# A chunk's denominators inverted in three parts, between segments of edge work

**Profile.** The page is one execution under the profiler, slowest core; times in us unless marked ns, Lnnn a source line. Parts: engine busy times, 40 slices in busy tenths (PEclk is TensorE's granted clock), DMA queues, the critical chain, the costliest instruction groups (busy, mean ns, idle before and its releaser), DMA issues.

```text
span 1794.7 us, 24470 instructions
## 1 busy us (share of the span) xinstructions
PE 1339.2 (75%) x5630; PEld 1043.3 (58%) x5631; DVE 828.4 (46%) x2765; ACT 377.5 (21%) x594; POOL 882.5 (49%) x922
## 2 busy tenths in 40 slices
PE   4778788878889954287067887777879983399996
PEld 3657567656667743176045555566667772176674
DVE  7974565555545575021412224665565443023314
ACT  3422222122210051032322120000000041224331
POOL 2137777777777601300577777776667302301011
PEclk8989899989999955587568898898889985699998
DMA  8523333333343300586434343343233102524320
GB/s 309 221 69 116 105 118 117 103 118 104 104 135 103 87 1 18 162 251 216 136 120 134 120 134 119 118 118 104 86 91 104 56 1 98 173 73 134 111 82 22
DMA packets 103888, 205.99 MB, mean 115 GB/s; under 512 B 18560, under 2 KB 66127, under 8 KB 102812
## 3 DMA queue, kind: packets, MB, share of 16 engines
q0 software_dynamic: 42768, 115.15, 21.6%
q1 hardware_dynamic: 61068, 90.26, 15.0%
HBM read 161.04 MB, written 45.86 MB: 115 GB/s over the span
## 4 chain that ended last, share of the span: by engine, by line
PE 61%; DVE 16%; issue 7%; ACT 4%; POOL 4%; DVEq 3%; SPq 2%; DMA 2%; POOLq 0%; ACTq 0%
PE ps L1438 26%; PE ps L1622 6%; PE ps L1611 6%; PE ps L1420 4%; PE ps L1327 2%; DVE TE L1104 2%; POOL slots L529 2%; DVE Wk L1002 2%; PE ps L1520 2%; PE ps L1554 2%; DVE m L999 2%; PE ps L1353 2%; PE ps L1321 2%; PE ps L1534 1%; POOL ring L536 1%
## 5 line engine op out<-in xcount | busy, mean ns | idle before, releaser
L504 POOL DMA_INDIRECT ring<-table,src x784 | 752.5, 960 | 271.4 <-issue 249.3
L1438 PE MATMUL ps<-ring,oh 128*128 x2336 | 583.4, 407 | 107.5 <-DVE oh L933 93.9
L1438 PEld LDWEIGHTS ps<-ring,oh 128*128 128x128 f32 x2336 | 466.1, 204 | 219.8 <-issue 149.0
L933 DVE TENSOR_SCALAR oh<-iota,dst 128x128 f32 x1168 | 258.9, 308 | 351.3 <-PE ps L1438 252.3
L546 POOL DMA_INDIRECT out_dram<-Wk,oidx x32 | 31.5, 985 | 209.9 <-DVEq L1275 188.4
L1622 PE MATMUL ps<-ring,acc 128*128 128x256 f32 (+1 forms) x512 | 112.7, 381 | 0.8 <-ACT acc L801 0.8
L1611 PE MATMUL ps<-xT,ring 128*128 128x489 f32 x256 | 108.7, 584 | 1.1 <-issue 1.1
L1622 PEld LDWEIGHTS ps<-ring,acc 128*128 128x128 f32 (+1 forms) x512 | 94.4, 186 | 17.2 <-ACT acc L801 1.5
L1321 PE MATMUL ps<-ident,XN 128*128 128x128 f32 x200 | 35.9, 346 | 91.1 <-ACT XN L592 58.7
L1257 DVE TENSOR_TENSOR Wk<-ps,lng 128x768 f32<-128x768 f32 x7 | 6.7, 958 | 192.7 <-PE ps L1622 192.7
L1321 PEld LDWEIGHTS ps<-ident,XN 128*128 128x128 f32 x200 | 32.1, 187 | 92.1 <-issue 66.3
(11 more groups left out here) (301 smaller groups left out, 1754.6 us busy)
## 6 DMA issues: line engine op xcount, KB each, us to landing
ring<-w_dram SPq DMA_DIRECT2D x16, 1024.0 KB, 7.2
ring<-table,src POOLq DMA_INDIRECT x784, 2.8
slots<-acc SPq DMA_DIRECT2D x4, 1792.0 KB, 8.2
xT<-xnT_d SPq DMA_DIRECT2D x10, 640.0 KB, 4.6
ring<-ew_dram SPq DMA_DIRECT2D x32, 192.5 KB, 2.7
acc<-ew_dram SPq DMA_DIRECT2D x24, 192.5 KB, 2.7
xnT_d<-xT SPq DMA_DIRECT2D x7, 640.0 KB, 3.9
slots<-acc SPq DMA_DIRECT2D x4, 1040.0 KB, 10.7
```

What stands on the lines that cost most here:

```text
L504: gp.indirect_dma_start(ring4[:, g % R, j, 0:D], None, table[L], bass.IndirectOffsetOnAxis(ap=src[:, t:t + 1], axis=0)).then_inc(slot_in[g ...
L933: i = v.tensor_scalar(oh[:, j, :], iota[:, bass.ds(w128, P)], dst[:, bass.ds(g4 + j, 1)], None, ALU.is_equal)
L1438: i = mm(ps[:, bass.ds(((n + n0) % 2) * B + 6 * B, AP_)], oh[:, j, :], ring[:, bass.ds((g % R) * (GT * AP_) + j * AP_, AP_)], start=j == 0 ...
```

**Starting point.**

| what | before |
| --- | --- |
| time, median of 3 runs (lowest to highest) | 1796.41 us (1795.48 to 1797.03) |
| the profiled execution's own time | 1796.49 us |
| its span | 1794.7 us |
| TensorE matmuls busy, whole span | 1339.2 us (75%) |
| VectorE busy, whole span | 828.4 us (46%) |
| GpSimd busy, whole span | 882.5 us (49%) |
| 1094 to 1320 us (query phase): TensorE busy, granted clock | 171.40 of 226 us, 0.86 |
| 1320 to 1420 us (last segment): TensorE busy, granted clock | 99.24 of 100 us, 1.00 |

**Computes.**

```python
# edges (self loops added): a sum over the incoming edges of each node
msg = x[row] * norm[:, None]
agg = jax.ops.segment_sum(msg, col, num_segments=N)
return agg @ W.T + b
...
# linear attention, 8 heads
q = jax.nn.elu(q) + 1.0
k = jax.nn.elu(k) + 1.0
k_sum = k.sum(axis=2)
D_inv = 1.0 / jnp.maximum(jnp.einsum('bhnd,bhd->bhn', q, k_sum), 1e-06)
context = jnp.einsum('bhnd,bhne->bhde', k, v)
attn = jnp.einsum('bhnd,bhde->bhne', q, context) * D_inv[..., None]
out = attn.transpose(0, 2, 1, 3).reshape(B, N, C)
out = jnp.einsum('bnc,oc->bno', out, Wproj) + bproj
```

**Modification.** The one inversion of 1280 columns becomes three of 427, 427 and 426 columns, the first after the segment it followed before, the others after the next two segments. The product with the projection is issued on TensorE after the chunk's last segment, where before two segments followed it; on VectorE the bias and the product are added to the rows at the chunk's end.

```diff
                     else:
-                        ch.loop(c, 3)
+                        ch.loop(c, 7)
+                        thirds = (0, 427, 854, KD * CN)
+
+                        def inverse(k):
+                            q = slice(thirds[k], thirds[k + 1])
+                            do(v.tensor_scalar(flat(ex)[:, q], ps[:, q], 1e-6, None, ALU.max))
+                            do(v.reciprocal(flat(ex)[:, q], flat(ex)[:, q]))
+                            return v.tensor_tensor(QT[:, q], QT[:, q], flat(ex)[:, q], ALU.mult)
+
                         segment(L, c * parts + at0, n0, 1, 2)
                         held("b_den_in_psum", c + 1)
-                        do(v.tensor_scalar(flat(ex), ps[:, 0:KD * CN], 1e-6, None, ALU.max))
-                        do(v.reciprocal(flat(ex), flat(ex)))
-                        for j in range(CT):
-                            q = slice(j * D, (j + 1) * D)
-                            i = v.tensor_tensor(QT[:, q], QT[:, q], flat(ex)[:, q], ALU.mult)
-                        i.then_inc(S["b_q_scaled"], 1)
+                        inverse(0)
+                        segment(L, c * parts + at0, n0, 2, 3)
+                        inverse(1)
+                        segment(L, c * parts + at0, n0, 3, 4)
+                        inverse(2).then_inc(S["b_q_scaled"], 1)
                         for j in range(CT):
                             i = v.tensor_tensor(rows(c, j), rows(c, j), brow[:, 0, :], ALU.add)
                         do(i)
-                        segment(L, c * parts + at0, n0, 2, 3)
                         held("b_y_in_psum", c + (NC + 1))
                         v.tensor_tensor(rows(c), rows(c), ps[:, 3 * B:3 * B + CT * D].rearrange("p (j f) -> p j f", f=D), ALU.add).then_inc(S["b_y_read"], 1)
-                        segment(L, c * parts + at0, n0, 3, 4)
                 ch.end(NC)
...
-                        segment(L, c * parts + at0, n0, 1, 2)
+                        segment(L, c * parts + at0, n0, 1, 4)
                         held("b_q_scaled", c + 2)
                         held("b_y_read", v5(L, c))
                         for j in range(CT):
...
                         i.then_inc(S["b_y_in_psum"], 1)
-                    segment(L, c * parts + at0, n0, (5, 2)[L], (7, 4)[L])
+                    if L == 0:
+                        segment(L, c * parts + at0, n0, 5, 7)
```

**Estimate beforehand.** TensorE was taken as pace-maker of the second layer's query phase, stopped once a chunk by VectorE's inversion (46.3 us in all). Chunk losses plus the fifth chunk's uncovered end were summed to about 8 us slower: 1804 us, range 1792 to 1816.

**Effect.** The edit hardly moved the run time (+0.39%).

| what | before | changed |
| --- | --- | --- |
| time, median of 7 runs (lowest to highest) | 1796.41 us (1794.05 to 1797.68) | 1803.24 us (1799.92 to 1806.96) |
| ratio, 95% interval | | 1.0039 [1.0026, 1.0051] |
| the profiled execution's own time, its span | 1796.49 us, 1794.7 us | 1806.96 us, 1805.2 us |

The changed kernel is 6.8 us slower. The execution that was profiled is the slowest of its seven, so its span shows more than the median does; a second profile of the same kernel is among the experiments. From the page after: the engines' busy time and the costliest group of TensorE (busy time, mean ns of one record; idle time before them and what ended most of it).

The account below looks back on a forecast made before the run.

Parts of the forecast that it names:

- A part's price: Query phase, each third of the inversion: 4.2 us on VectorE, about 6.9 us until TensorE restarts, gap some 4.5 us.
- The slow pair: Behind each of a chunk's two gaps a pair of tiles can take 6.47 us, against 3.74 us after 0.94 us.
- The sum over the chunks: Chunks with a segment of two pairs then one lose about 3 us each, those with one then two about 1 us.
- The fifth chunk: Last third, product and its addition stand uncovered behind the long last segment: 1 to 3 us more.
- The other side: Rival: shorter gaps leave TensorE at full speed, thirds hide behind a pair; 3 us a chunk gained, 1782 us; faster 0.19.

**Why the prediction was right, and where it was off.**

**The main cause.** The change moves TensorE's wait instead of removing it, and the new waits leave TensorE at the lower clock where the pairs and the next stage need it. Ahead of the product and of the pairs TensorE waited 48.2 us in the query phase before; it waits 44.1 us in the changed kernel, 37.1 us of them ahead of pairs. From the first query product to the next stage's last router product TensorE was busy 12.5 us longer with the same matmuls (12.0 us in a second profile of the changed kernel), while its idle time fell only by 3.5 to 4 us: 8 to 9 us lost in that stretch, 6.8 us (ratio 1.0039 [1.0026, 1.0051]) in the time. With idle matmuls put into the waits behind the first two parts the first four chunks went from 183.7 us back to the 180.75 us of before; with such matmuls in the last wait behind the fifth chunk, the start of the next stage went from 68.8 and 66.9 us back to 64.0 us, against 64.2 us before. What neither filling takes away is the fifth chunk's bare end: with it that stretch is 0.8 to 2.5 us longer than before in four profiles, and 0.5 us shorter in a fifth.

**The time.** 1804 us were forecast, in a range of 1792 to 1816, with slower as the likeliest outcome; 1803.24 us were measured. The forecast's terms do not add up to its 8 us: twice 3 us and twice 1 us for the first four chunks and 1 to 3 us for the fifth chunk's end make 9 to 11 us. That the time came out so close is in part luck, as the errors below show.

**A part's price, right.** The forecast put 4.2 us on a third of the inversion, 2.05 us on entering a segment and 0.83 us on the first half of its one-hots, and gave 6.9 us in all (they add up to 7.1 us); from the work TensorE has left it put a wait of some 4.5 us behind a part and 2 us ahead of the product. The third took 4.3 us (1205.99 to 1210.31), TensorE went on 7.3 us after its start, and the waits behind the first part were 3.7 to 5.0 us, those ahead of the product 2.3 to 2.4 us in three chunks and none in two. Two slips in the sum offset each other: the 2.05 us run from the start of the multiplication, so its 0.6 us are counted twice, and from the first one-hot's start TensorE needed 1.39 us and not 0.83. Behind the second part the wait was 4.7 to 5.0 us only in the two chunks with a segment of two pairs and then one; in the other three it was 1.0 to 1.6 us, because VectorE was already at the second part while TensorE still did its one slow pair.

**The slow pair, right in kind.** A pair behind a wait was forecast at about 6.5 us against 3.74 us, from a row of the same layer. Seven pairs took 5.3 to 6.7 us (two of them estimated from rows that hold two pairs); in one such pair the mean granted clock was 0.61, nearer the 1.2 GHz than the 2.4 GHz level, behind a wait of 4.96 us, and it was 1.00 in the pairs after. The Trainium skill, in "TensorE: Matmul & The Clock Gate", section "HAM oscillation — how this bites in real kernels", describes the same for a kernel that waits for a DMA between its bursts of matmuls: TensorE's clock falls in each wait, and every burst starts cold. This trace agrees for the waits of 3.7 to 5.0 us behind a part, each of which had a slow pair behind it; behind waits of 2.3 to 2.4 us the product was slow in one chunk (6.24 us) and not in two (4.55 and 4.56 us).

**The sum over the chunks, too high.** The step that failed is "the chunks with a segment of two pairs and then one lose about 3 us each, those with one and then two about 1 us". Two of the first kind lost 0.2 and 2.0 us, two of the second 0.25 and 0.5 us: 2.95 us for four chunks where some 8 us stood. The slow pair was charged in full, but a part of it runs while VectorE inverts the next third, when TensorE would wait anyway: with the waits behind the parts filled, the pairs of these chunks took 13.0 us less (85.3 in place of 98.4 us), and the chunks only 3.0 us less. And in the first chunk the pairs behind a wait took 5.3 us and not 6.5.

**The fifth chunk, right in the main, but not its echo.** 1 to 3 us were forecast for the third, the product and its addition standing bare behind the last segment; 1.4 us were measured, and 2.3 us in a second profile. From the last pair to the next stage's first transposes 9.7 us passed in place of 1.1 us, and most of this came back through a fifth chunk without the long wait in its middle. What was not in the sum at all is the start of the next stage, 4.6 us longer in one profile and 2.7 us in the other: after waits in a row its first product took 7.6 and 7.2 us in place of 4.6 us. In three other kernels with such an end (only the fifth chunk changed; the inversion left whole; the waits behind the parts filled) it was 1.0 to 1.1 us longer. With the fifth chunk alone left as it was, the loss was 3.6 us; with that chunk alone changed, 6.2 us; the whole change beside them, 9.7 us. So by the medians the fifth chunk's end with the next stage's start weighs more than the four chunks, where the forecast had it the other way round; the intervals of the two losses (2.0 to 6.3 us, 3.6 to 9.7 us) overlap, so the order is likely and not shown. In the two profiles of the changed kernel the two errors, of about 5 us up and 3 to 5 us down, cancelled.

**The other side, excluded.** That the shorter waits would leave TensorE at full speed and the thirds hide behind a pair was priced at 3 us gained a chunk. Even with the waits behind the parts filled, and every pair behind them at 3.74 us, the four chunks were only as long as before, though TensorE was busy 4.9 us less with its own work: for 46.9 us of them it stood idle or ran idle matmuls, where before the change it stood idle for 42.0 us. VectorE is at most half a pair ahead with its one-hots, so a third's 4.3 us and the way back into a segment do not hide behind the 2.3 us of work that TensorE has left. What the kernel before would gain from the full clock behind its own waits was not run.

**Which half of the change costs.** With the product moved to the chunk's end and the inversion left whole, the kernel took 1808.4 us, 14 us more than before and 4.4 us more than with the thirds. The wait of 8.4 to 9.8 us ahead of the product became one of 10.1 to 11.3 us ahead of a pair. Cutting the inversion helps against that, but not enough to pay for the move.

**What to carry to other kernels.**

Cutting a long operation into parts hides it only if the consumer has more work in hand than one part takes, the producer's way back into its loop included: here 7.3 us against some 2.3 us, so each part left a wait of its own. Before trading one long wait for several short ones, look at what stands behind each: a matmul burst behind a wait of 3.7 to 5.0 us began at the lower clock, and the work that now follows the waits pays for it. Charge for a slow burst only what no other wait covers: 13.0 us of slower pairs made the four chunks 3.0 us longer. In the last trip of a loop, ask what the moved step will have to cover it; here nothing did, and the next stage's first product ran at the lower clock as well.

**What was not expected of the hardware.**

Waits of the same length did not always end alike: ahead of the product TensorE waited 2.38 us in one chunk and 2.28 us in the next, and the product took 4.55 us and 6.24 us. In the second case the granted clock was 1.00 through the wait and fell only with the product under way (0.72 on average). At the seam waits of 2.30, 2.87 and 1.33 us with short bursts between them were enough for a product at 7.64 us (granted clock 0.59), while 2.7 us of idle matmuls in the middle one kept it at 4.58 us. Six such matmuls, whose result nothing reads, left the start of the next stage at 64.0 us; in the five profiles that end the fifth chunk on the product without them it took 65.2 to 68.8 us.
